# Own buffers and loads issued in a row for the last batch's convolution units, and inner rows by two wide transfers

### Which function is being tuned?

```python
def _branch(x5, w, g, b, axis):
    y = jnp.moveaxis(x5, axis, 1)
    p = jnp.stack([y.max(axis=1), y.mean(axis=1)], axis=1)
    z = lax.conv_general_dilated(p, w, window_strides=(1, 1, 1), padding=[(1, 1), (1, 1), (1, 1)],
                                 dimension_numbers=('NCDHW', 'OIDHW', 'NCDHW'))
    mu = z.mean()
    var = ((z - mu) ** 2).mean()
    z = (z - mu) * lax.rsqrt(var + EPS) * g + b
    return x5 * jnp.moveaxis(jax.nn.sigmoid(z), 1, axis)
...
y1 = _branch(x5, w_str, gamma[0], beta[0], 2)    # over channels
y2 = _branch(x5, w_sr, gamma[1], beta[1], 1)     # over T
y3 = _branch(x5, w_trh, gamma[2], beta[2], 3)    # over rows
y4 = _branch(x5, w_trw, gamma[3], beta[3], 4)    # over columns
out = 0.25 * (y1 + y2 + y3 + y4)
...
x = x + _L0_conv_ref(_gn(x), ...)
```

### What was edited?

Units of the last batch that come after the ring's present ones get input buffers in the four tile slots (kind "2") and in scratch memory (kind "34"), and output buffers in the memory of the pooled rows. The end of the first pass has a sequence of its own on SyncE: loads first, then the stores and the tile loads of the second pass. In every batch, the four inner rows of a kind "2" unit come by two transfers of 80 partitions in place of four of 20 partitions with two pieces each; the two edge rows stay as they are.

```diff
+LOADS2 = 2 + CB2
...
+        first_high = len([k for k in unit_step if k < SECOND])
+        tail = units[first_high:]
+        old = {"2": tail[0][1] + RING2, "34": [u for kind, u in tail if kind == "34"][0] + RING34, "1": 2}
+
+        def at_end(e, kind, u):
+
+            return isinstance(e, int) and e == B - 1 and u >= old[kind]
+
+        def unit_input(e, kind, u):
+
+            if kind == "1":
+                return IN1B[:, u, :]
+            if not at_end(e, kind, u):
+                return IN2B[:, u % RING2, :] if kind == "2" else IN34B[:, u % RING34, :]
+            k = u - old[kind]
+            if kind == "2":
+                return V[:, k // 2, k % 2 * CB2 * IN2:(k % 2 + 1) * CB2 * IN2]
+            place = HT.offset if k == 0 else JUNK_.offset
+            return S[:, place:place + CB34 * IN34]
+
+        def unit_output(e, kind, u):
+
+            if kind == "1":
+                return Z1B[:, u, :]
+            if not at_end(e, kind, u):
+                return Z2B[:, u % RING2, :] if kind == "2" else Z34B[:, u % RING34, :]
+            k = u - old[kind]
+            flat = P34.rearrange("p a b -> p (a b)")
+            if kind == "2":
+                return flat[:, k * CB2 * N2:(k + 1) * CB2 * N2]
+            low_ = (UNITS2 - old["2"]) * CB2 * N2 + k * CB34 * 2 * N34
+            return flat[:, low_:low_ + CB34 * 2 * N34]
...
             def unit_in(e, kind, u):
                 ring = RING[kind]
-                if u >= ring:
-                    sp.wait_ge(unit_mm, e * NU + q_of(kind, u - ring) + 1)
+                if at_end(e, kind, u):
+                    up = in_end[u if kind == "2" else UNITS2 + u]
+                else:
+                    up = {"2": in2, "34": in34, "1": in1}[kind][u % ring]
+                    if u >= ring:
+                        sp.wait_ge(unit_mm, e * NU + q_of(kind, u - ring) + 1)
+                dst = unit_input(e, kind, u)
                 if kind == "2":
-                    for r in range(QIN):
-                        at_ = (r - 1) * PLANE2 if 1 <= r <= QO else (QO - 1) * PLANE2 - W if r == 0 else W
-                        rows = p2_d[e, CO * CB2 * u:CO * CB2 * (u + 1) + 2, :].rearrange("c (k n) -> (c k) n", k=2)
-                        rows = dims(rows[0:2 * CIN], at_, (CO * ROW2, CB2), (1, IN2))
-                        sp.dma_start(IN2B[2 * CIN * r:2 * CIN * (r + 1), u % RING2, :].rearrange("p (k n) -> p k n", k=CB2),
-                                     rows).then_inc(in2[u % RING2], 16)
+                    rows = p2_d[e, CO * CB2 * u:CO * CB2 * (u + 1) + 2, :].rearrange("c (k n) -> (c k) n", k=2)
+                    for k in range(CB2):
+                        inner = bass.AP(tensor=rows.tensor, offset=rows.offset + k * CO * ROW2,
+                                        ap=[[PLANE2, QO], [PL2, 2 * CIN], [1, IN2]])
+                        sp.dma_start(dst[2 * CIN:2 * CIN * (QO + 1), k * IN2:(k + 1) * IN2], inner).then_inc(up, 16)
+                    for r, at_ in ((0, (QO - 1) * PLANE2 - W), (QO + 1, W)):
+                        edge = dims(rows[0:2 * CIN], at_, (CO * ROW2, CB2), (1, IN2))
+                        sp.dma_start(dst[2 * CIN * r:2 * CIN * (r + 1), :].rearrange("p (k n) -> p k n", k=CB2),
+                                     edge).then_inc(up, 16)
                 elif kind == "34":
                     for r in range(QIN):
                         at_ = (r - 1) * PLANE34 if 1 <= r <= QO else (QO - 1) * PLANE34 - SLOT34 if r == 0 else SLOT34
                         rows = p34_d[e, CO * CB34 * u:CO * CB34 * (u + 1) + 2, :].rearrange("c (k n) -> (c k) n", k=2)
                         rows = dims(rows[0:2 * CIN], at_, (CO * ROW34, CB34), (1, IN34))
-                        sp.dma_start(IN34B[2 * CIN * r:2 * CIN * (r + 1), u % RING34, :].rearrange("p (k n) -> p k n", k=CB34),
-                                     rows).then_inc(in34[u % RING34], 16)
+                        sp.dma_start(dst[2 * CIN * r:2 * CIN * (r + 1), :].rearrange("p (k n) -> p k n", k=CB34),
+                                     rows).then_inc(up, 16)
...
-                if last and i == SECOND + 1:
-
-
-                    free_slot(sp, B * STEPS)
-                    sp.dma_start(G2F[0:TEAR, :], k_sel).then_inc(sel_in, 16)
-                if last and SECOND + 2 <= i < SECOND + 2 + SLOTS:
-                    k = i - SECOND - 2
-                    sp.dma_start(V[:, k, :], xt[0, 0, k]).then_inc(y_in[k], 16)
-                if last and i == SECOND + 2 + SLOTS:
-                    sp.dma_start(G2Z, z2_d[0, 0:P, :]).then_inc(z2_in, 16)
...
+                if i + 1 == SECOND and not first and not last:
+                    s1_store(b - 1)
                     sp.wait_ge(pads_out, PADS)
-                    sp.wait_ge(p2_out[1], (e + 1) * 16)
-                    sp.wait_ge(p34_out[1], (e + 1) * 16)
+                    sp.wait_ge(p2_out[1], b * 16)
+                    sp.wait_ge(p34_out[1], b * 16)
                     units_in(b, SECOND)
 
-            run(sp, step1)
+            def p1_store(e):
+
+                sp.wait_ge(cb_up, (e + 1) * T)
+                sp.dma_start(p1_d[e, 1:T + 1, :].rearrange("t (k i) -> k t i", i=SQ32),
+                             CB[0:NSQ].rearrange("p (t i) -> p t i", i=SQ32)).then_inc(p1_out, 16)
+
+            def s1_store(e):
+
+                sp.wait_ge(cs_up, e + 1)
+                for ch in range(CHUNKS):
+                    row = ch % 4 * COLS + ch // 4 * T
+                    sp.dma_start(s1_d[e, 1:T + 1, ch * CH:(ch + 1) * CH], CS[row:row + T]).then_inc(s1_out, 16)
+
+            def end():
+
+                e = B - 1
+                sp.wait_ge(pads_out, PADS)
+                sp.wait_ge(p2_out[1], B * 16)
+                sp.wait_ge(p34_out[1], B * 16)
+                free_slot(sp, B * STEPS)
+                for kind, u in tail[:3]:
+                    unit_in(e, kind, u)
+                for e_, q, kind, u in placed(B, SECOND - 1):
+                    unit_store(e_, q, kind, u)
+                unit_in(e, *tail[3])
+                s1_store(e)
+                p1_store(e)
+                sp.dma_start(G2F[0:TEAR, :], k_sel).then_inc(sel_in, 16)
+                for kind, u in tail[4:-2]:
+                    unit_in(e, kind, u)
+                sp.dma_start(G2Z, z2_d[0, 0:P, :]).then_inc(z2_in, 16)
+                sp.wait_ge(s1_out, B * 16 * CHUNKS)
+                sp.wait_ge(p1_out, B * 16)
+                for kind, u in tail[-2:]:
+                    unit_in(e, kind, u)
+                left = [sum(1 for kind, u in tail if kind == "2" and u >= old["2"] and (u - old["2"]) // 2 == k)
+                        for k in range(SLOTS)]
+                for number, (kind, u) in enumerate(tail):
+                    unit_store(e, first_high + number, kind, u)
+                    if kind == "2" and u >= old["2"]:
+                        k = (u - old["2"]) // 2
+                        left[k] -= 1
+                        if not left[k]:
+                            sp.dma_start(V[:, k, :], xt[0, 0, k]).then_inc(y_in[k], 16)
+
+            for i in range(STEPS):
+                step1(0, i, True, False)
+            with sp.Fori(1, B) as b:
+                for i in range(STEPS):
+                    step1(b, i, False, False)
+            for i in range(SECOND):
+                step1(B, i, False, True)
+            end()
...
-                act.wait_ge(outs[u % ring], (e * per + u // ring) * 16)
+                if at_end(e, kind, u):
+                    act.wait_ge(p34_out[0], B * 16)
+                    act.wait_ge(p34_out[1], B * 16)
+                else:
+                    act.wait_ge(outs[u % ring], (e * per + u // ring) * 16)
+                dst = unit_output(e, kind, u)
...
+                data = unit_input(e, kind, u)
+                if at_end(e, kind, u):
+                    pe.wait_ge(*((in_end[u], 16 * LOADS2) if kind == "2" else (in_end[UNITS2 + u], 16 * QIN)))
+                elif kind == "2":
+                    pe.wait_ge(in2[u % RING2], (e * (UNITS2 // RING2) + u // RING2 + 1) * 16 * LOADS2)
```

More of the change, by code:

```diff
@@ L180, in build @@
         WT = take(PROWS, W // 2)
-        JUNK = take(HW, dt=BF16)
+        JUNK_ = take(HW // 2)
+        JUNK = JUNK_.bitcast(BF16)
         JUNK2 = take(AROWS, W, dt=BF16)
+        spare = take(max(0, CB34 * IN34 - HW // 2 - AROWS * W // 2) + 1)
         JUNK3 = take(2, CB2 * N2, dt=BF16)
@@ L281, in build @@
         in1 = [sem(f"in1_{i}") for i in range(2)]
+        in_end = [sem(f"in_end{k}") for k in range(UNITS2 + UNITS34)]
         unit_mm = sem("unit_mm")
@@ L481, in unit_store @@
                 sp.wait_ge(unit_out, e * NU + q + 1)
+                src = unit_output(e, kind, u)
                 if kind == "2":
                     rows = z2_d[e, CO * CB2 * u:CO * CB2 * (u + 1), :].rearrange("(k c) (m n) -> (c m) k n", k=CB2, n=N2)
-                    sp.dma_start(rows, Z2B[:, u % RING2, :].rearrange("p (k n) -> p k n", n=N2)).then_inc(z2_out[u % RING2], 16)
```

(31 more changed lines are left out.)

### What did one profiled run look like?

The page is one execution under the profiler, slowest core; times in us unless marked ns, Lnnn a source line. Parts: engine busy times, 40 slices in busy tenths (PEclk is TensorE's granted clock), DMA queues, the critical chain, the costliest instruction groups (busy, mean ns, idle before and its releaser), DMA issues.

```text
span 3569.2 us, 51890 instructions
## 1 busy us (share of the span) xinstructions
PE 3150.6 (88%) x15076; PEld 1995.3 (56%) x15076; DVE 2999.7 (84%) x2610; ACT 2152.7 (60%) x6413; POOL 1465.5 (41%) x1271
## 2 busy tenths in 40 slices
PE   6788998999999998999999995488898988888888
PEld 4556766766766766766766752344444444444444
DVE  6999998998999998998998992377777777777776
ACT  4676776776776777767777760245444444544443
POOL 2697676776766766766766761000000000000000
PEclk8889999999999999999999997799999999999999
DMA  3266667666767667667767746479899999999998
GB/s 125 91 221 214 194 220 219 197 218 219 211 213 218 214 200 220 220 189 224 230 173 230 235 139 204 149 280 369 350 351 360 355 355 361 366 354 350 359 356 326
DMA packets 234135, 899.31 MB, mean 252 GB/s; under 512 B 80407, under 2 KB 144711, under 8 KB 178375
## 3 DMA queue, kind: packets, MB, share of 16 engines
q1 hardware_dynamic: 233847, 896.16, 72.9%
HBM read 575.64 MB, written 320.43 MB: 251 GB/s over the span
## 4 chain that ended last, share of the span: by engine, by line
POOL 29%; issue 23%; PE 18%; DVE 13%; ACT 7%; DMA 2%; SPq 1%; POOLq 1%; DVEq 0%; ACTq 0%
POOL S L660 9%; PE PS L1234 8%; PE PS L1237 8%; POOL S L673 6%; POOL S L669 5%; DVE S L1077 4%; ACT S L818 4%; ACT S L836 3%; POOL S L666 3%; POOL S L688 3%; POOL S L683 2%; DVE S L419 2%; DVE S L423 2%; PE PS L1126 1%; DVE S L1006 1%
## 5 line engine op out<-in xcount | busy, mean ns | idle before, releaser
L836 ACT ACTIVATE S<-PS,S 128x1344 f32<-128x1344 f32 (+1 forms) x384 | 455.6, 1221 | 664.3 <-PE PS L1237 660.8
L1126 PE MATMUL PS<-S 120*128 120x392 f32 (+3 forms) x2304 | 758.8, 482 | 90.3 <-DMA S<-p_d 90.3
L1151 PE MATMUL PS<-S 128*128 128x224 f32 x3584 | 753.2, 370 | 64.9 <-DMA S<-x 48.7
L1151 PEld LDWEIGHTS PS<-S 128*128 128x128 f32 x3584 | 709.4, 201 | 87.8 <-issue 48.9
L1234 PE MATMUL PS<-S 112*128 112x448 bf16 (+1 forms) x2688 | 678.3, 361 | 83.1 <-ACT S L836 82.3
L1077 DVE SCALAR_TENSOR_TENSOR S<-S 128x3136 f32<-128x3136 f32 x128 | 445.7, 3482 | 325.8 <-ACT S L836 325.8
L660 POOL TENSOR_TENSOR S<-S 128x2240 f32<-128x2240 f32 x96 | 476.4, 4963 | 498.4 <-DVE S L969 496.6
L1237 PE MATMUL PS<-S 128*128 128x448 bf16 x2688 | 671.5, 358 | 0.0
L1126 PEld LDWEIGHTS PS<-S 120*128 120x128 f32 x2304 | 440.4, 197 | 324.2 <-issue 319.3
L748 ACT ACTIVATE S<-S 128x56 bf16<-128x56 f32 x2048 | 484.6, 244 | 5.6 <-issue 5.6
L1234 PEld LDWEIGHTS PS<-S 112*128 112x128 bf16 (+1 forms) x2688 | 256.4, 99 | 332.6 <-ACT S L836 93.4
(11 more groups left out here) (111 smaller groups left out, 3153.6 us busy)
## 6 DMA issues: line engine op xcount, KB each, us to landing
S<-x SPq DMA_DIRECT2D x256, 1568.0 KB, 9.1
out<-S SPq DMA_DIRECT2D x128, 1568.0 KB, 6.3
S<-p_d SPq DMA_DIRECT2D x768, 122.5 KB
p_d<-S SPq DMA_DIRECT2D x16, 3360.0 KB, 11.0
S<-p_d SPq DMA_DIRECT2D x192, 140.0 KB
z_d<-S SPq DMA_DIRECT2D x128, 196.0 KB, 9.1
S<-z_d SPq DMA_DIRECT2D x16, 1568.0 KB, 11.1
p_d<-S SPq DMA_DIRECT2D x16, 1344.0 KB, 14.1
```

The lines of the kernel that those rows point to most:

```text
L836: nc.scalar.activation(AB[:, j % 2, 3 * CH * gr:3 * CH * gr + nb * CH].rearrange("p (n c) -> p n c", c=CH), PS[:, bank:bank + nb, 0:CH], A ...
L1126: last = nc.tensor.matmul(dst, band_[:, tap, :], src, start=(number == 0), stop=(number == TAPS - 1), skip_group_check=True)
L1151: ins = nc.tensor.matmul(PS[:, HSUM, 0:HB], IDN, V[:, i % SLOTS, ch * HB:(ch + 1) * HB], start=(ch == 0), stop=(ch == HW // HB - 1))
```

### How fast was the old version?

| what | us |
|---|---|
| median of 3 runs | 3576.03 (3575.99 to 3584.78) |
| the profiled execution's own time | 3571.03 |
| its span in the profile | 3569.2 |
| TensorE busy | 3150.6 (88%) |
| VectorE busy | 2999.7 (84%) |
| ScalarE busy | 2152.7 (60%) |
| GpSimd busy | 1465.5 (41%) |
| first matmul of the last batch's units of the second half | starts at 2175.6 |
| first matmuls of the second pass on gates | start at 2315 |

### What happened to the run time?

The kernel now needs 3.8% more time.

| | before | after |
|---|---|---|
| median, us | 3579.20 (4 runs) | 3713.26 (4 runs) |
| ratio, 95% interval | | 1.0376 (1.0351 to 1.0400) |
| span of the profiled execution | 3569.2 | 3719.7 |
| first store of the last planes issued | 2155.67 | 2297.11 |
| load of all units' "1" outputs issued (L591, now L669) | 2281.73 | 2431.97 |

The kernel became 3.8% slower. The two stamps in the table cut both profiles into three stretches, at which the windows view gives these sums. Its columns are: busy us and instructions of TensorE, its weight loads, VectorE, ScalarE and GpSimd; granted TensorE clock; busy share of the DMA engines; GB/s. First before, then after.

What follows compares the result with a forecast made beforehand. TensorE (2246 us) and DMA (2254) were taken to bound the first pass's end, near 2252 instead of 2279.5: 28 us less. With nothing gained in the steady part and the rest moving along, 3548 us, range 3537 to 3561.

Steps and rivals of the forecast that it cites:

- The step that failed: Steady part of the first pass: VectorE busy in nearly every microsecond, so fewer transfer issues should gain nothing.
- The rival that was named: Steady part: wide transfers spread worse over DMA engines, units land later and hold TensorE; 3598 us, slower given 0.03.
- The end of the pass: Last batch's fourteen units for second-half channels: the whole gain, 28 us, comes from here.
- TensorE's short waits: Last fourteen units: seven waits on loads, 28.3 us, from the ring of two; own buffers let inputs start early.
- the higher clock: Last fourteen units: a large unit took 5.71 us, later 4.46; work without gaps may gain some 5 us.
- The forecast end of 2252 us: End of the first pass: near 2252 us instead of 2279.5, between TensorE's 2246 and DMA's 2254.
- The 96 us of DMA work: End of first pass: DMA 64.1% busy over 150 us; about 85 us of transfers must fit from 2168.5 us.
- What follows ... moves with it: Statistics, gates and second pass: same work, moving with the earlier end, as all its large inputs are loaded by then.

Runs made afterwards that it cites:

- one of two rows: Kernel before, with a large unit's inner rows as four transfers of 40 partitions (two rows each, 2 engines): 4200.67 us against 3579.61, ratio 1.1739.

### Why was the prediction wrong?

The prediction was 3548 us with a range to 3561; measured were 3713.26 us, 134 us slower than before (3579.20) where 28 faster were forecast.

*The main cause.* Two wide transfers of 80 partitions replace four of 20 in every batch, and a wide one runs on 4 of the 16 DMA engines where a narrow one runs on 10: the packets of these loads that were under way at once were most often 4 in place of 10. The wide one's source has an outermost dimension of 4 (rows), the narrow one's of 20. Transfers that were not touched come late with them: from 500 to 1800 us ScalarE waited 104.2 us for stores in place of 44.8, TensorE 60.5 us for tile loads in place of 31.3, and the issues of the kind "34" loads, which the change leaves as they were, took SyncE 616 ns in the median in place of 343. Of the 16 reports of a tile load the last four came late: the 13th stood 1.41 us behind the 12th in the mean in place of 0.12. With the wide transfers alone put into the kernel before, it took 3725.35 us against 3580.80; in the full change, with only the order of the source's two outer dimensions exchanged (outer count 80, 16 engines; the rows land in other partitions, while number, bytes and matmuls stay), 3543.88 us.

*The step that failed.* "In the steady part of the first pass VectorE is busy in nearly every microsecond, so fewer transfer issues for a large unit should gain nothing there" (2047 of the 2156 us) was about right of gains and said nothing of losses: the sum put the steady part at 0. The transfers were counted by their issues and bytes, and never by the engines that carry them. The steady part went from 2155.67 to 2297.11 us up to the last store of planes, 141 of the 150 us between the two profiles. "VectorE is busy" was read as slack for the other engines, but the slack did not cover what the wide transfers cost: some 20 us a batch came through (in the chains of waits one long piece of each batch recurs every 263 to 266 us before and every 283 to 287 after).

*The rival that was named.* "Two wide transfers spread worse over the DMA engines ... 50 us more there against 28 gained gives 3598 us" has the right mechanism at about a third of its size, and all ways to a slower kernel together had 3 chances in 100. With the engines counted it could have been sized from the shapes: the inner rows of a unit are 490 KB; on 10 engines that is 49 KB for each, on 4 engines 123 KB, and 16 units a batch make 1.2 MB more on each of the four. At 21.8 KB per us (896 MB in 69.2% of 16 engines' 3720 us, an estimate) that is 54 us of engine time a batch more, of which 20 appeared as time.

*The end of the pass.* The forecast was that own input buffers remove TensorE's short waits between the last fourteen units. That was right in the main: with own buffers and narrow transfers, the seven waits of 28.3 us became two of 5.7, TensorE's work fell from 75.6 us to 63.2 (15.16 + 4.86 + 36.23 + 6.94), where 5 us were forecast for the higher clock, and the last matmul ended at 2243.4 us instead of 2279.5. The forecast end of 2252 us was then missed in another place. The next step, the load of the last units' outputs, was issued at 2261.93 us, 18.6 us after the last matmul in place of 2.3. The last stores stood behind four tile loads and other stores on SyncE's queue; that this is the reason is read from the chain of waits and not tested by a run. The forecast had let DMA end 8 us behind TensorE (2254 against 2246), for a DMA that is busy throughout; it was busy 81% of the stretch up to the last matmul. The 96 us of DMA work behind that bound also held some 4 us that come after the last matmul (36% of 2279.5 to 2290 us). So the end of the pass gave 18.5 us (126.1 to 107.5), not 28, and the kernel with own buffers and narrow transfers took 3559.75 us against 3580.80. In the full change even this was lost: from the store of planes to the next step it took 134.9 us against 126.1, with the last matmul 19 us ahead of that step. The 3543.88 us with 16 engines lie near the forecast of 3548, but in part by luck: in the profiles the end gave 21.5 of 27.5 us there, and the rest came from stretches in which no gain was forecast.

*The rest.* "What follows ... moves with it" held: the second pass took 1287.5 us before and 1287.7 after.

### What carries over to other kernels?

Before merging narrow transfers into a wide one, look at the outermost dimension of both sides: it decides how many DMA engines carry the transfer, and the partition count alone does not. With rows and channels ordered so that the outer strides fold into one, the same wide transfer ran on 16 engines instead of 4 and took 169 us less; here it would still need constants that match the new order of partitions. A falling mean DMA share (69.2% in place of 72.9%) beside growing waits on transfers that nobody touched was here the sign of a few overloaded engines. And when loads are pulled ahead, it is worth looking at where the last small stores stand: here they came behind large loads that nobody needed yet, and the next step started 18.6 us after the last matmul in place of 2.3. No run put them in front.

### What did the runs show of the hardware that was not expected?

A transfer's count of engines can be read from the page of the profile, as the change in the number of small packets against four narrow transfers of 10 engines each: minus 4096 for 128 units with 4 engines for each of two wide transfers, minus 1024 with 16. The updates that DMA makes to the semaphores of these loads tell the same: 11 for a narrow transfer, 5 for a wide one, 16 for a wide one with the source's outer dimensions exchanged, 3 for one of two rows, so one for each engine and, below 16, one more. The issue of a transfer on SyncE is not of fixed length: those of the kind "34" loads took 343 ns in the median before and 616 ns with the four engines loaded, at most 8.5 us; with narrow transfers and own buffers, and with 16 engines, it was 336 and 364 ns. TensorE's mean granted clock in the stretch from the planes' store to the last matmul was 0.79 in the kernel before and 0.86 with narrow transfers and own buffers, where the matmuls mostly follow each other without gaps; a large unit took 4.4 us in the gapless part ((36.23 - 2*4.86) / 6), against 5.71 at the start of the stretch before.
